# A transformer block's expert stage: raw late weights kept in place, x kept in SBUF, two accumulators in HBM instead of three

## The chip, the cores and the metric

The kernel runs on one core of one Trainium2 chip. The metric is device time in microseconds for one launch. Of the core's engines, TensorE (PE) multiplies matrices, VectorE (DVE) and ScalarE (ACT) work elementwise, GpSimd (POOL) issues the indirect transfers here, and SyncE (SP) issues the plain ones. SBUF is the on-chip memory (128 partitions), PSUM holds matmul results, HBM is the memory outside.

## The reference, cut to what matters

The block is an attention layer, then a layer of experts. Only the second is touched. For 2048 tokens of 256 numbers:

```
x = x + ga * attention(layernorm(x) ...)          # not touched
h = layernorm(x) * (1 + cb) + sb
probs = softmax(h @ router_w.T)                   # 16 experts
top_vals, top_idx = top_k(probs, 4)               # normalised to sum 1 -> comb[n, e]
y[e] = (silu(h @ w_gate[e]) * (h @ w_up[e])) @ w_down[e]      # 256 -> 176 -> 256
routed = sum over e of y[e] * comb[:, e]
shared = sigmoid(h @ sh_gate_w) * ((silu(h @ sh_gate) * (h @ sh_up)) @ sh_down)   # 256 -> 704 -> 256
out = x + gb * (routed + shared)
```

All of it is float32.

## The kernel before, in words

**Precision.** A float32 product is made of matmuls on operands split in two: a high part (the number rounded to the fast matmul type float32r, by a copy on ACT) and a low part (the number less its high part, by a subtraction on DVE). `product` makes three matmuls of such a pair. So each expert's weights are needed as high part (1216 columns of 128 partitions: gate and up, then down) and low part (the first 960 columns). The last 256 columns, down's second half, are laid out so that their high part stands in the first 64 partitions and their low part in the other 64 of the same block.

**Memory.** `w_ex` holds the 16 split experts: 1216 + 960 columns each. The places of experts 7 to 15 are used by other things while the shared experts run (`h2`, `w_sh`, `act_split`, and `stage`, the two buffers through which raw weights come in). `xs` is an HBM array with the token rows grouped by expert and padded to tiles of 128; `acc` are the accumulators in HBM, of 2048 + 128 rows. The 128 rows behind take what padding adds.

**Order of the work.** In the attention stage SP fills the accumulators: of `acc[0]` only the 128 extra rows, `acc[1]` and `acc[2]` whole. After the attention:
- Router and shared experts. 20 steps of up and down matmuls (`up`, `down`), DVE adds their result to `x_acc` four tiles at a time (`evacuate`, semaphore `y_added`). POOL scatters the rows to `xs` by 64 indirect transfers (`scattered`). In between, experts 0 to 6 are loaded, copied and split. SP stores `x_acc`, now x plus the shared part, to `acc[0]` (`store_acc`, `acc_set`), which frees x's place: three stage buffers for raw weights are laid over it (`stage_r`).
- Routed experts: 79 tiles of 128 rows (`NTILE`). Each tile i of one expert: SP loads its rows (`load_xs`, eight buffers), PE transposes them (`turn_h`), ACT and DVE split them (`h_high`, `h_low`), PE makes gate and up (`gate_up`), ACT and DVE the activation, PE transposes and multiplies it by down (`down_r`), DVE weighs the result (`weigh_y`, tile `y_out`, four buffers), and POOL adds its rows to `acc[i % NACC]` by an indirect accumulating transfer (`add_rows`). An add to an accumulator waits until the add before it to the same accumulator has landed (`wait_added`). SP's row load for tile t waits for the add of tile t - 8.
- Late experts 7 to 15. Tile i can have at most expert i, so `gate_up(i)` waits for i + 1 split experts. After the tiles in `late_at` (0, 2, 3, 5, 6, 8, 9, 11, 12) ACT copies one expert's high part, and DVE makes its low part a step later. Their loads stand on SP's queue among the row loads (`late_load`).
- The ending. With all adds landed, the accumulators are loaded in quarters, DVE adds the three (two additions a quarter), and the quarters are stored.

Every engine runs its own program in written order, and waits stand at fixed places of it.

Of the kernel before, what the change touches and what calls it, by code (L numbers as in the profile page):

```python
# [53 lines left out]
NY = 4  # L54
NACC = 3
NCONST = E + E * E + TOPK + NTILE + E
# [25 lines left out]
def build(nc, d):  # L82
    with ExitStack() as ctx:
# [214 lines left out]
        with nc.Block() as block:  # L298
            @block.sync
            def _(sp):  # L300
# [43 lines left out]
                pads = d["pads"]  # L344
                sp.dma_start(acc[0][S:S + P, :], pads[:, 0:HID]).then_inc(filled, 16)
                for b in range(1, NACC):
                    sp.dma_start(acc[b].rearrange("(t p) n -> p t n", p=P), bc(pads[:, 0:HID], 1, NT + 1)).then_inc(filled, 16)
# [777 lines left out]
        with ExitStack() as ff:  # L1125
# [9 lines left out]
            act_split = at("act_split", H2 + 32768 + 8 * SH_COLS, [P, 2, 2, TG], F32R)  # L1135
            stage = at("stage", (NPREX - 1) * EXB, [P, 2, EX_COLS])
            off = max(E * EXB, H2 + 32768 + 8 * SH_COLS + 16 * TG)
            rows = at("rows2", off, [P, NT, ROW])
# [17 lines left out]
            fin_b = at("fin_b", 16384, [P, NT, HID])  # L1156
            fin_c = at("fin_c", 32768, [P, NT, HID])
            y_tmp = ln_mod
            stage_r = x_acc[:].rearrange("p t n -> p (t n)")

# [3 lines left out]
            def scratch(name, shape, dt=F32):  # L1164
# [41 lines left out]
                     "norm_half h2_ready h2_turned h2_high h2T_ready lgT_done lgT_ready lg_turned lg_shifted lg_exp sel_ready rank_done idx_ready "  # L1206
                     "router_done e_ready gate_done up_done silu_done su_done act_high act_low down_done y_step y_added acc_set "
                     "ex_in0 ex_in1 exr_in0 exr_in1 exr_in2 ex_high ex_low scattered h_turned h_high h_split gu_done silu_r_done act_done a_turned a_high a_split "
                     "y_done w_ready y_ready added0 added1 added2 fin_half fin_ready r_step pads_set")
            f = {n: sem("f_" + n, ff) for n in names.split()}  # L1210
            fin_in = [sem(f"fin_in{n}", ff) for n in range(NTG)]
            xs_in = [sem(f"xs_in{b}", ff) for b in range(NXS)]
            G_BANK, U_BANK, Y_BANK = 0, 2, 4
            NGT = NTG * NSH
            late_at = {3 * (k // 2) + 2 * (k % 2): NPREX - 1 + k for k in range(E - NPREX + 1)}
            late_load = {t + NXS + 1: e + 3 for t, e in late_at.items() if e + 3 < E}
            split_at = {6: 0, 9: 1, 12: 2, 15: 3, 18: 4, 20: 5, 22: 6}
# [10 lines left out]

            def stage_of(e):

                if e < NPREX - 1:
                    return stage[:, e % 2, :]
                b = (e - NPREX + 1) % 3
                return stage_r[:, b * EX_COLS:(b + 1) * EX_COLS]

            def stage_sem(e):

                if e < NPREX - 1:
                    return f[f"ex_in{e % 2}"], 16 * (e // 2 + 1)
                k = e - NPREX + 1  # L1240
                return f[f"exr_in{k % 3}"], 16 * (k // 3 + 1)

            with nc.Block() as block:
                @block.sync
                def _(sp):
                    sp.dma_start(w_rt[:].rearrange("p (k n) -> p k n", k=KH), d["w_rt"].rearrange("(k p) n -> p k n", p=P)).then_inc(f["rt_in"], 16)
                    sp.dma_start(sh_raw[:], d["w_sh"]).then_inc(f["sh_in"], 16)
                    sp.dma_start(tri_in[:], d["tri"]).then_inc(f["rt_in"], 16)
                    sp.dma_start(consts[:], d["consts"].partition_broadcast(P)).then_inc(f["rt_in"], 16)

                    def load_expert(e):
                        s_in, n = stage_sem(e)
                        sp.dma_start(stage_of(e), d["w_ex"][e]).then_inc(s_in, 16)

                    def store_acc(n):
                        sp.wait_ge(f["y_added"], n + 1)
                        sp.dma_start(acc[0][n * TG:(n + 1) * TG, :].rearrange("(t p) n -> p t n", p=P),
                                     x_acc[:, n * TPG:(n + 1) * TPG, :]).then_inc(f["acc_set"], 16)

                    def load_xs(t):  # L1260
                        if t >= NXS:
                            wait_added(sp, t - NXS)
                        sp.dma_start(xs_t[:, t % NXS, :], xs[t * P:(t + 1) * P, :]).then_inc(xs_in[t % NXS], 16)

                    sp.wait_ge(f["router_done"], 1)
                    load_expert(0)
                    load_expert(1)
                    for e in range(2, NPREX - 1):
                        sp.wait_ge(f["ex_low"], e - 1)
                        load_expert(e)  # L1270
# [24 lines left out]
                    sp.wait_ge(f["out_stored"], 16 * NTG)  # L1295
# [163 lines left out]
                def _(act):  # L1459
# [43 lines left out]
                    def expert_high(e):  # L1503

                        s_in, n = stage_sem(e)
                        act.wait_ge(s_in, n)
                        if e == NPREX - 1:
                            act.wait_ge(f["ex_low"], e)
                        a.copy(w_ex[:, e, 0:EX_COLS], stage_of(e)).then_inc(f["ex_high"], 1)

# [32 lines left out]
                    for i in range(NTILE):  # L1543
# [5 lines left out]
                        if i in late_at:  # L1549
                            expert_high(late_at[i])  # L1550
                    for t in range(NTILE - NACC, NTILE):
# [5 lines left out]
                def _(pool):  # L1557
# [20 lines left out]

                    pool.wait_ge(f["acc_set"], 16 * NTG)
                    for i in range(NTILE):  # L1580
# [5 lines left out]
                def _(dve):  # L1586
# [153 lines left out]
                    def expert_low(e):  # L1740

                        dve.wait_ge(f["ex_high"], e + 1)
                        both, half = slice(EX_LOW, EX_COLS), slice(P // 2, P)
                        v.tensor_tensor(w_ex[half, e, both], stage_of(e)[half, both], w_ex[half, e, both].bitcast(F32), ALU.subtract)
                        v.tensor_tensor(w_ex[:, e, EX_COLS:], stage_of(e)[:, 0:EX_LOW], w_ex[:, e, 0:EX_LOW].bitcast(F32), ALU.subtract).then_inc(f["ex_low"], 1)

# [75 lines left out]
                    for i in range(NTILE):  # L1822
# [7 lines left out]
                        if i - 1 in late_at:  # L1830
                            expert_low(late_at[i - 1])
# [88 lines left out]
```

## Time and profile before

| | us |
|---|---|
| median of 3 runs | 1312.12 (1308.37 to 1313.27) |
| the profiled execution | 1310.54 |
| its span | 1308.8 |
| mean granted clock of TensorE over the span | 0.956 |
| busy in the span: PE / DVE / ACT / POOL | 1179.3 / 966.2 / 890.6 / 513.1 |

How to read it: times in rows are microseconds from the span's start. A busy engine need not be the one that matters; what counts is read from each stage. The granted clock is the share of full speed that TensorE was given: it has two levels, 0.5 (1.2 GHz) and 1.0 (2.4 GHz), and a mean between them is a mix. A row names line, engine, operation, and output <- input by the program's names. SPq stands for a transfer's issue on SP.

### The profile page before, as it was taken

To read this page: it belongs to the slowest core of one execution; us is meant where nothing else is said; L and a number is where in the kernel's file an instruction comes from. 1 tells how busy PE (TensorE), PEld (TensorE's weight loads), DVE (VectorE), ACT (ScalarE), POOL (GpSimd) and SP (SyncE) were. 2 spreads that over 40 slices of the span, in tenths; PEclk is the share of its full clock that TensorE was granted. 3 is DMA by queue.
4 is the path that set the end of the run, shared out by engine and by line. 5 is a ranking of instruction groups with operands and counts; after the bars stand their busy time and mean duration, and the time that the engine had idled before them with its cause. 6 is when DMAs were issued, how large, how long until landed. Compare 5 with 4: busy or idle time off the path is not lost. (4 is left out here: it accounts for less than half of the span.)

```text
span 1308.8 us, 24464 instructions
## 1 busy us (share of the span) xinstructions
PE 1179.3 (90%) x7525; PEld 1029.3 (79%) x7525; DVE 966.2 (74%) x2582; ACT 890.6 (68%) x3209; POOL 513.1 (39%) x416
## 2 busy tenths in 40 slices
PE   4979999999999999999999999987779956799990
PEld 3868888888888888888888888876468845689890
DVE  7468878787888878787887778765885546677773
ACT  3479999889898998989898898873313323344440
POOL 3123334343333333333433433331027724467661
PEclk8789999999999999999999999998899978899995
DMA  8062111111111111111120000002015546577768
GB/s 295 1 185 71 30 36 30 36 31 35 39 29 36 30 36 32 33 39 29 28 68 2 2 1 2 1 1 81 1 56 173 187 151 143 110 121 126 123 108 269
DMA packets 78864, 91.71 MB, mean 70 GB/s; under 512 B 14417, under 2 KB 72754, under 8 KB 78258
## 3 DMA queue, kind: packets, MB, share of 16 engines
q1 hardware_dynamic: 62034, 68.75, 17.3%
q0 software_dynamic: 14448, 19.31, 8.9%
q10 hardware_dynamic: 2256, 2.10, 0.5%
q8 instruction: 64, 1.05, 0.3%
q14 instruction: 62, 0.51, 0.1%
HBM read 66.63 MB, written 40.66 MB: 82 GB/s over the span
## 5 line engine op out<-in xcount | busy, mean ns | idle before, releaser
L627 ACT ACTIVATE prob<-psum,nmx,rstd_q 128x256 f32<-128x256 f32 (+16 forms) x512 | 242.6, 520 | 0.0
L1081 POOL TENSOR_TENSOR prob<-prob,inv 128x512 f32<-128x512 f32 x64 | 83.1, 1298 | 299.1 <-DVE inv L820 299.1
L400 PE MATMUL psum<-w_split,h_now 128*128 128x512 f32 x384 | 159.8, 416 | 3.9 <-DVE h_now L875 3.9
L1085 POOL TENSOR_TENSOR rstd<-ms_eps,half_const 128x4 f32<-128x4 f32 x64 | 88.3, 1379 | 191.1 <-DVE ms_eps L786 191.1
L1576 POOL DMA_INDIRECT acc<-y_out,xs_t x79 | 124.2, 1572 | 97.1 <-DVE y_out L1813 92.1
L402 PE MATMUL psum<-w_split,h_now 128*128 128x512 f32 x384 | 153.8, 401 | 0.0
L401 PE MATMUL psum<-w_split,h_now 128*128 128x512 f32 x384 | 153.4, 400 | 0.0
L607 ACT ACTIVATE squares<-qk_tok 128x128 f32<-128x128 f32 x512 | 152.1, 305 | 0.7 <-DVE qk_tok L779 0.4
L455 PEld LDWEIGHTS psum<-probT,v_ring 128*128 128x128 f32 x1024 | 119.2, 192 | 13.0 <-ACT probT L649 13.0
L455 PE MATMUL psum<-probT,v_ring 128*128 128x128 f32 x1024 | 126.9, 277 | 0.0
L627 ACT ACTIVATION_READ_ACCUMULATOR prob<-psum,nmx,rstd_q 128x1 f32 x512 | 122.1, 238 | 0.0
L400 PE MATMUL psum<-keys,qT 128*128 128x266 f32 (+15 forms) x256 | 107.8, 421 | 0.0
L440 PE MATMUL psum<-ident,prob 128*128 128x128 f32 (+7 forms) x768 | 104.7, 272 | 1.6 <-DVE prob L823 1.4
L607 ACT ACTIVATION_READ_ACCUMULATOR squares<-qk_tok 128x1 f32 x512 | 99.1, 194 | 0.0
L1569 POOL DMA_INDIRECT xs<-rows,idx x64 | 69.4, 1084 | 72.0 <-DVE idx L1714 52.8
L440 PEld LDWEIGHTS psum<-ident,prob 128*128 128x128 f32 (+7 forms) x768 | 88.8, 134 | 4.8 <-DVE prob L823 1.8
L402 PEld LDWEIGHTS psum<-w_split,h_now 128*128 128x128 f32 x384 | 73.2, 191 | 17.3
L1093 POOL TENSOR_TENSOR rstd<-ms_eps,half_const 128x4 f32<-128x4 f32 x64 | 66.6, 1040 | 51.0 <-DVE ms_eps L788 51.0
L400 PEld LDWEIGHTS psum<-w_split,h_now 128*128 128x128 f32 x384 | 73.7, 192 | 16.0 <-DVE h_now L875 4.1
L649 ACT COPY probT<-psum 128x512 f32<-128x512 f32 x128 | 68.7, 588 | 24.6 <-PE psum L440 24.4
L401 PEld LDWEIGHTS psum<-w_split,h_now 128*128 128x128 f32 x384 | 74.3, 193 | 12.1
L424 PE MATMUL psum<-mask,ident_b 128*128 128x266 bf16 (+15 forms) x256 | 79.5, 311 | 4.7 <-ACT prob L627 2.5
(299 smaller groups left out, 3629.9 us busy)
## 6 DMA issues: line engine op xcount, KB each, us to landing
xs<-in_pads SPq DMA_DIRECT2D x45, 273.0 KB, 3.4
xs_t<-xs SPq DMA_DIRECT2D x79, 136.5 KB, 2.6
x_acc<-in_w_ex SPq DMA_DIRECT2D x9, 608.0 KB, 5.8
w_stage<-in_w_groups SPq DMA_DIRECT2D x48, 96.0 KB, 1.9
acc<-in_pads SPq DMA_DIRECT2D x2, 2176.0 KB, 14.7
stage<-in_w_ex SPq DMA_DIRECT2D x7, 608.0 KB, 4.6
sh_raw<-in_w_sh SPq DMA_DIRECT2D x1, 2304.0 KB, 8.3
x_acc<-in_x SPq DMA_DIRECT2D x2, 1024.0 KB, 7.1
```

Source lines behind the costliest of these rows:

```text
L400: t.matmul(out, lhs[1], rhs[0], start=start, stop=False)
L401: t.matmul(out, lhs[0], rhs[0], start=False, stop=False)
L402: last[0] = t.matmul(out, lhs[0], rhs[1], start=False, stop=stop)
L424: t.matmul(out, ident_b[:], mask[:, i, 0:n], start=True, stop=False)
L440: ins = t.transpose(psum[0:n, t_banks[c], h * P:(h + 1) * P], prob[:, h, lo:lo + n], ident[:])
L455: t.matmul(psum[:, V_BANK, h * P:(h + 1) * P], v_ring[:, c, h * HD:(h + 1) * HD], probT[:, c, h, :], start=False, stop=True, skip_group_ch ...
L607: ins = a.activation(squares[:, h, :], qk_tok[:, m, h, :], ACT.Square, accum_out=ms[:, m, h:h + 1])
L627: ins = a.activation(prob[:, h, lo:hi], psum[:, SC_BANK + h, lo:hi], ACT.Exp, bias=nmx[:, c, h:h + 1], scale=rstd_q[:, h:h + 1], accum_out ...
L1081: g.tensor_tensor(prob[:, heads, at], prob[:, heads, at], bc(inv[:, 0, heads], 2, 2 * P), ALU.mult).then_inc(s["prob_ready"], 1)
L1085: g.tensor_tensor(rstd[:, 0, :], ms_eps[:, 0, :], half_const[:, 0:HG], ALU.pow).then_inc(s["rstd_ready"], 1)
L1569: g.indirect_dma_start(xs[:], bass.IndirectOffsetOnAxis(ap=idx[:, c:c + 1], axis=0), rows[:, i, :], None).then_inc(f["scattered"], 16)
L1576: g.indirect_dma_start(acc[i % NACC][:], bass.IndirectOffsetOnAxis(ap=xs_t[:, i % NXS, ROW - 1:ROW].bitcast(U32), axis=0), y_out[:, i % NY ...
```

## The change

Three things change in the expert stage.

1. x stays in SBUF. `store_acc` and `acc_set` are gone; the routed rows go to two accumulators (`NACC = 2`), both filled whole in the attention stage. At the end these two are loaded, and DVE adds both and `x_acc`.
2. Raw weights of experts 7 to 15 are loaded where their low part will stand (`load_raw`): 960 columns each. The other 256 columns of all nine come by one transfer to a block of their own (`raw_both`). ACT copies from both places (`raw_high`), DVE subtracts in place (`raw_low`).
3. SP's order. After the last shared matmul and the last scatter it loads four tiles' rows, the common block, experts 7 and 8, four more tiles' rows, experts 9 to 15, and then the rows of the other tiles.

```diff
-NACC = 3
+NACC = 2
...
-                sp.dma_start(acc[0][S:S + P, :], pads[:, 0:HID]).then_inc(filled, 16)
-                for b in range(1, NACC):
+                for b in range(NACC):
                     sp.dma_start(acc[b].rearrange("(t p) n -> p t n", p=P), bc(pads[:, 0:HID], 1, NT + 1)).then_inc(filled, 16)
...
+            raw_both = at("raw_both", E * EXB, [P, E - NPREX + 1, HID])
...
-            stage_r = x_acc[:].rearrange("p t n -> p (t n)")
...
-            late_load = {t + NXS + 1: e + 3 for t, e in late_at.items() if e + 3 < E}
...
+                    def load_raw(e):
+
+                        sp.dma_start(w_ex[:, e, EX_COLS:].bitcast(F32), d["w_ex"][e][:, 0:EX_LOW]).then_inc(raw_in[e - NPREX + 1], 16)
...
-                        if e % 2 == 0 and e < 6:
-                            store_acc(e // 2 - 1)
-                    store_acc(2)
-                    store_acc(3)
-                    sp.wait_ge(f["acc_set"], 16 * NTG)
+                    sp.wait_ge(f["down_done"], NGT)
                     sp.wait_ge(f["scattered"], 16 * NT * TOPK)
-                    for t in range(NXS):
+                    for t in range(4):
                         load_xs(t)
-                    for e in range(NPREX - 1, NPREX + 2):
-                        load_expert(e)
+                    sp.wait_ge(f["ex_low"], NPREX - 1)
+                    sp.dma_start(raw_both[:], d["w_ex"][NPREX - 1:E].rearrange("e p n -> p e n")[:, :, EX_LOW:EX_COLS]).then_inc(f["both_in"], 16)
+                    load_raw(NPREX - 1)
+                    load_raw(NPREX)
+                    for t in range(4, NXS):
+                        load_xs(t)
+                    for e in range(NPREX + 1, E):
+                        load_raw(e)
                     for t in range(NXS, NTILE):
                         load_xs(t)
-                        if t in late_load:
-                            sp.wait_ge(f["ex_low"], late_load[t] - 2)
-                            load_expert(late_load[t])
...
-                        sp.dma_start(fin_c[:, n * TPG:(n + 1) * TPG, :], acc[2][n * TG:(n + 1) * TG, :].rearrange("(t p) n -> p t n", p=P)).then_inc(fin_in[n], 16)
...
+                    def raw_high(e):
+
+                        act.wait_ge(raw_in[e - NPREX + 1], 16)
+                        act.wait_ge(f["both_in"], 16)
+                        a.copy(w_ex[:, e, 0:EX_LOW], w_ex[:, e, EX_COLS:].bitcast(F32))
+                        a.copy(w_ex[:, e, EX_LOW:EX_COLS], raw_both[:, e - NPREX + 1, :]).then_inc(f["ex_high"], 1)
...
-                    pool.wait_ge(f["acc_set"], 16 * NTG)
...
+                    def raw_low(e):
+
+                        dve.wait_ge(f["ex_high"], e + 1)
+                        both, half = slice(EX_LOW, EX_COLS), slice(P // 2, P)
+                        v.tensor_tensor(w_ex[half, e, both], raw_both[half, e - NPREX + 1, :], w_ex[half, e, both].bitcast(F32), ALU.subtract)
+                        raw = w_ex[:, e, EX_COLS:].bitcast(F32)
+                        v.tensor_tensor(w_ex[:, e, EX_COLS:], raw, w_ex[:, e, 0:EX_LOW].bitcast(F32), ALU.subtract).then_inc(f["ex_low"], 1)
...
-                        dve.wait_ge(fin_in[n], 48)
+                        dve.wait_ge(fin_in[n], 32)
                         at_n = slice(n * TPG, (n + 1) * TPG)
-                        v.tensor_tensor(fin_b[:, at_n, :], fin_b[:, at_n, :], fin_c[:, at_n, :], ALU.add).then_inc(f["fin_half"], 1)
+                        v.tensor_tensor(fin_b[:, at_n, :], fin_b[:, at_n, :], x_acc[:, at_n, :], ALU.add).then_inc(f["fin_half"], 1)
```

SP's transfers from the last stores of x on, before the change (`stage` and `x_acc` <- `in_w_ex` are raw weights, `acc` <- `x_acc` the stores of x, `xs_t` <- `xs` the rows of a tile):

```order
L1253 DMA stage<-in_w_ex 128x1216 x2
L1257 DMA acc<-x_acc 128x4x256 x2
L1263 DMA xs_t<-xs 128x273 x8
L1253 DMA x_acc<-in_w_ex 128x1216 x3
L1263 DMA xs_t<-xs 128x273 x2
L1253 DMA x_acc<-in_w_ex 128x1216
L1263 DMA xs_t<-xs 128x273 x2
L1253 DMA x_acc<-in_w_ex 128x1216
L1263 DMA xs_t<-xs 128x273
```

The same place on SP after it:

```order
L1237 DMA stage<-in_w_ex 128x1216 x7
L1246 DMA xs_t<-xs 128x273 x4
L1259 DMA raw_both<-in_w_ex 128x9x256
L1241 DMA w_ex<-in_w_ex 128x960 x2
L1246 DMA xs_t<-xs 128x273 x4
L1241 DMA w_ex<-in_w_ex 128x960 x7
L1246 DMA xs_t<-xs 128x273 x71
```

The stores of x are gone, and all nine late experts stand ahead of the rows of tile 8, where before six of them stood among the rows of tiles 9 to 17.

ACT's instructions of the first routed tiles after the change (`hs` is the high part of the rows, `silu_r` the activation, `acs` its high part):

```order
L1509 CAST hs<-psum 128x256 x2
L1516 ACTIVATE silu_r<-psum 128x176
L1509 CAST hs<-psum 128x256
L1516 ACTIVATE silu_r<-psum 128x176
L1523 CAST acs<-psum 128x256
L1493 CAST w_ex<-w_ex 128x960
L1494 CAST w_ex<-raw_both 128x256
L1509 CAST hs<-psum 128x256
```

Two copies stand where one of 1216 columns stood (L1509 of the kernel before); nothing else moved on ACT.

## Rows read from the trace of the kernel before

**Rows 1.** Busy time by stretch: from:to, length, engines (instructions), granted clock, DMA share, GB/s.
```profile
1079.00:1091.00 12.00, 9.79 (x66) 8.68 (x65) 11.37 (x36) 5.49 (x13) 7.12 (x4) 1.00 0.55 110
1091.00:1137.00 46.00, 28.31 (x154) 26.70 (x152) 26.41 (x85) 16.28 (x37) 16.03 (x11) 0.81 0.59 133
1137.00:1277.00 140.00, 135.96 (x933) 124.19 (x930) 103.82 (x433) 59.48 (x185) 98.05 (x64) 1.00 0.73 118
```

**Rows 2.** Waits of 1062 to 1140 us: total us, times, longest.
```profile
ACT w_ex L1509 <- DMA x_acc<-in_w_ex: 19.5, 6, 5.5
```

**Rows 3.** The chain that ended last, 1056 to 1084 us: start, us, what.
```profile
1062.72 2.92 DMA acc<-x_acc
1065.65 0.33 SPq L1263
...
1069.66 6.68 DMA x_acc<-in_w_ex
```

**Rows 4.** POOL's last scatter (timeline), and scatters to landing in 1056 to 1062 us.
```profile
1058.06 0.96 POOL L1569 DMA_INDIRECT xs<-rows,idx  x1 [0.30 <-issue]
...
xs<-rows,idx POOLq DMA_INDIRECT x3, 2.5
```

**Rows 5.** DMA traffic of 1060 to 1080 us in slices of 0.5 us.
```profile
GB/s 0 0 0 0 0 0 0 238 350 348 113 0 0 116 243 262 142 258 315 278 135 181 290 298 385 398 370 397 409 370 418 379 165 49 58 49 39 19 0 0
```

**Rows 6.** ACT's timeline: start, us, instruction, idle before and releaser.
```profile
1074.10 0.37 ACT L1538 CAST acs<-psum 128x256 fp32r<-128x256 f32 x1
1076.36 1.20 ACT L1509 CAST w_ex<-x_acc 128x1216 fp32r<-128x1216 f32 x1 [1.89 <-DMA x_acc<-in_w_ex]
```

**Rows 7.** DVE's timeline: y_out of tiles 0 to 3 and 14, one low part.
```profile
1078.99 0.48 DVE L1813 SCALAR_TENSOR_TENSOR y_out<-psum,w_col,gates 128x256 f32<-128x256 f32 x1
...
1079.94 1.16 DVE L1745 TENSOR_TENSOR w_ex<-x_acc,w_ex 128x960 fp32r<-128x960 f32 x1
...
1082.14 0.48 DVE L1813 SCALAR_TENSOR_TENSOR y_out<-psum,w_col,gates 128x256 f32<-128x256 f32 x1
...
1083.99 0.48 DVE L1813 SCALAR_TENSOR_TENSOR y_out<-psum,w_col,gates 128x256 f32<-128x256 f32 x1
...
1087.13 0.48 DVE L1813 SCALAR_TENSOR_TENSOR y_out<-psum,w_col,gates 128x256 f32<-128x256 f32 x1
...
1136.10 0.47 DVE L1813 SCALAR_TENSOR_TENSOR y_out<-psum,w_col,gates 128x256 f32<-128x256 f32 x1
```

**Rows 8.** Steady tiles on the timeline; adds to landing, 1137-1276 and 1079-1137 us.
```profile
1190.28 1.55 POOL L1576 DMA_INDIRECT acc<-y_out,xs_t  x1 [0.68 <-DVE y_out L1813]
1191.26 0.38 PE L1391 MATMUL psum<-ident,xs_t 128*128 128x128 f32 x2
1191.69 0.47 DVE L1813 SCALAR_TENSOR_TENSOR y_out<-psum,w_col,gates 128x256 f32<-128x256 f32 x1
1192.44 1.56 POOL L1576 DMA_INDIRECT acc<-y_out,xs_t  x1 [0.61 <-DVE y_out L1813]
...
DMA to landing us min/median/max: 3.6/3.9/4.9
...
DMA to landing us min/median/max: 3.8/4.4/6.7
```

**Rows 9.** Waits of 1140 to 1276 us; row loads to landing, 1137 to 1276 us.
```profile
POOL acc L1576 <- DMA acc<-y_out,xs_t: 4.4, 7, 0.7
...
xs_t<-xs SPq DMA_DIRECT2D x58, 136.5 KB, 2.6
```

**Rows 10.** The chain's last two adds: start, us, what.
```profile
1276.84 1.56 POOL acc L1576
...
1278.70 3.68 DMA acc<-y_out,xs_t
```

**Rows 11.** DMA traffic of 1282.4 to 1308.8 us in 40 slices, and its total.
```profile
GB/s 0 37 81 279 380 363 380 365 349 348 346 354 345 349 351 345 349 349 349 348 349 349 348 352 344 351 349 346 349 348 371 383 386 385 385 383 307 351 210 0
DMA packets 8448, 8.39 MB, mean 318 GB/s; under 512 B 256, under 2 KB 8448, under 8 KB 8448
```

More of the change, by code:

```diff
@@ L1156, in build @@
             fin_b = at("fin_b", 16384, [P, NT, HID])
-            fin_c = at("fin_c", 32768, [P, NT, HID])
             y_tmp = ln_mod
-            stage_r = x_acc[:].rearrange("p t n -> p (t n)")
             so = [0]
@@ L1206, in build @@
                      "norm_half h2_ready h2_turned h2_high h2T_ready lgT_done lgT_ready lg_turned lg_shifted lg_exp sel_ready rank_done idx_ready "
-                     "router_done e_ready gate_done up_done silu_done su_done act_high act_low down_done y_step y_added acc_set "
-                     "ex_in0 ex_in1 exr_in0 exr_in1 exr_in2 ex_high ex_low scattered h_turned h_high h_split gu_done silu_r_done act_done a_turned a_high a_split "
-                     "y_done w_ready y_ready added0 added1 added2 fin_half fin_ready r_step pads_set")
+                     "router_done e_ready gate_done up_done silu_done su_done act_high act_low down_done y_step y_added "
+                     "ex_in0 ex_in1 both_in ex_high ex_low scattered h_turned h_high h_split gu_done silu_r_done act_done a_turned a_high a_split "
+                     "y_done w_ready y_ready added0 added1 fin_half fin_ready r_step pads_set")
             f = {n: sem("f_" + n, ff) for n in names.split()}
@@ L1212, in build @@
             xs_in = [sem(f"xs_in{b}", ff) for b in range(NXS)]
+            raw_in = [sem(f"raw_in{e}", ff) for e in range(NPREX - 1, E)]
             G_BANK, U_BANK, Y_BANK = 0, 2, 4
@@ L1227, in wait_added @@
                 eng.wait_ge(f[f"added{t % NACC}"], 16 * (t // NACC + 1))
[L1229 to L1241, printed above, removed]
             with nc.Block() as block:
@@ L1251, in load_expert @@
                     def load_expert(e):
[L1252 to L1258, printed above, removed]
+                        sp.dma_start(stage[:, e % 2, :], d["w_ex"][e]).then_inc(f[f"ex_in{e % 2}"], 16)
+                    def load_raw(e):
+                        sp.dma_start(w_ex[:, e, EX_COLS:].bitcast(F32), d["w_ex"][e][:, 0:EX_LOW]).then_inc(raw_in[e - NPREX + 1], 16)
                     def load_xs(t):
@@ L1503, in expert_high @@
                     def expert_high(e):
[L1505 to L1509, printed above, removed]
+                        act.wait_ge(f[f"ex_in{e % 2}"], 16 * (e // 2 + 1))
+                        a.copy(w_ex[:, e, 0:EX_COLS], stage[:, e % 2, :]).then_inc(f["ex_high"], 1)
+                    def raw_high(e):
[3 more added lines that the diff above has]
+                        a.copy(w_ex[:, e, EX_LOW:EX_COLS], raw_both[:, e - NPREX + 1, :]).then_inc(f["ex_high"], 1)
                     gate(0)
@@ L1549, in _ @@
                         if i in late_at:
-                            expert_high(late_at[i])
+                            raw_high(late_at[i])
                     for t in range(NTILE - NACC, NTILE):
@@ L1743, in expert_low @@
                         both, half = slice(EX_LOW, EX_COLS), slice(P // 2, P)
-                        v.tensor_tensor(w_ex[half, e, both], stage_of(e)[half, both], w_ex[half, e, both].bitcast(F32), ALU.subtract)
-                        v.tensor_tensor(w_ex[:, e, EX_COLS:], stage_of(e)[:, 0:EX_LOW], w_ex[:, e, 0:EX_LOW].bitcast(F32), ALU.subtract).then_inc(f["ex_low"], 1)
+                        v.tensor_tensor(w_ex[half, e, both], stage[half, e % 2, both], w_ex[half, e, both].bitcast(F32), ALU.subtract)
+                        v.tensor_tensor(w_ex[:, e, EX_COLS:], stage[:, e % 2, 0:EX_LOW], w_ex[:, e, 0:EX_LOW].bitcast(F32), ALU.subtract).then_inc(f["ex_low"], 1)
+                    def raw_low(e):
[4 more added lines that the diff above has]
+                        v.tensor_tensor(w_ex[:, e, EX_COLS:], raw, w_ex[:, e, 0:EX_LOW].bitcast(F32), ALU.subtract).then_inc(f["ex_low"], 1)
                     def sh_low(j):
@@ L1830, in _ @@
                         if i - 1 in late_at:
-                            expert_low(late_at[i - 1])
+                            raw_low(late_at[i - 1])
                     weigh_y(NTILE - 1)
                     for n in range(NTG):
-                        dve.wait_ge(fin_in[n], 48)
+                        dve.wait_ge(fin_in[n], 32)
                         at_n = slice(n * TPG, (n + 1) * TPG)
-                        v.tensor_tensor(fin_b[:, at_n, :], fin_b[:, at_n, :], fin_c[:, at_n, :], ALU.add).then_inc(f["fin_half"], 1)
+                        v.tensor_tensor(fin_b[:, at_n, :], fin_b[:, at_n, :], x_acc[:, at_n, :], ALU.add).then_inc(f["fin_half"], 1)
                         dve.wait_ge(f["fin_half"], n + 1)
```

## The prediction

> **What bounds the kernel now.** I began with the busy times over stretches of the routed stage [rows 1]. From 1137 to 1277 us TensorE (PE) is busy for 136 of 140 us at the full granted clock (1.00, that is 2.4 GHz): these tiles are PE-bound. Before that they aren't: from 1091 to 1137 us PE works 28 of 46 us, at a granted 0.81. After the last tile no engine has work but VectorE (DVE), for sums, and the DMA engines are full [rows 11]. So three stretches have slack to win: the entry to the routed stage, the tiles that load late experts, and the ending.
>
> The waits of 1062 to 1140 us name the middle one [rows 2]: ScalarE (ACT) stood 19.5 us in six waits for staged weights of late experts. The program says why: on SP an expert's load stands behind a row load that waits for an add eight tiles back. The chain gives the entry [rows 3]: a store of x that lands 2.92 us after its issue at 1062.72, eight row loads, then an expert's load of 6.68 us.
>
> **Entry.** Removed: the store of x and the wait for it. The rows are scattered earlier: the last scatter is issued at 1058.06 us and a scatter there lands a median 2.5 us later [rows 4], at 1060.6. PE's last shared matmul is earlier than the store too, since DVE's sums on it come between. So SP's first row load goes from 1065.65 to 1060.65: -5.0 us. What is late next is expert 7. Before, 8 row loads and 3 experts, 2.96 MB, moved between 1065.65 and about 1079 us, where the traffic fades [rows 5]: 13.6 us. Now with expert 7 there are 4 row loads (0.56 MB), the common block raw_both (1.18 MB) and its own 0.49 MB: 2.23 MB, by the same rate 10.3 us, landed at 1070.9. ACT is ready for it at 1069.5 (1074.10 + 0.37 [rows 6] less 5.0) and waits 1.4 us, before 1.9. ACT's copy is now two, of 960 and 256 columns. 1216 columns took 1.20 us and 256 take 0.37 [rows 6]; on a straight line 960 take 1.0, the pair 1.35: +0.15 an expert. For this first one it shows; later DVE is the busier and hides it (uncovered: 9 x 0.15 = 1.4 us). The first y_out started 2.63 us after expert 7's copy [rows 6, 7]; now 1070.9 + 2.63 + 0.15 = 1073.7. The next comes 3.15 us later, at 1076.9 instead of 1082.14: **-5.2 us**. Tile 4's rows now queue behind raw_both and two experts (2.86 MB, 13.1 us, 1073.8), and at the steady lead of 0.43 us before y_out of tile 0 [rows 8] PE wants them at 1073.3; two tiles in hand cover half a microsecond, so 0 (0.5 without them). SP's new waits, for the shared stage's last matmul and the seventh expert's low part, are over before the scatters are.
>
> **The nine late experts.** Removed: loads chained to adds. Added: all nine loads issued at once. With the weights there the tiles go at DVE's pace, which a short stretch of before shows [rows 7]: with a low part 3.15 us from y_out to y_out (1083.99 to 1087.13), without one 1.85 (1082.14 to 1083.99). From the second y_out to the fifteenth there are 8 of the first kind and 5 of the second: 8 x 3.15 + 5 x 1.85 = 34.45 us, against 1136.10 - 1082.14 = 53.96 [rows 7]. DVE's two subtractions keep their shapes, 64x256 and 128x960. That the longer works in place is not in the trace: bounds 0 and, were it as slow again, 8 x 1.16 = +9.3 us [rows 7]; I take 0, by the nearest row. One new stall: tile 8's rows can be asked for only when add 0 has landed, 1074.5 + 4.4 [rows 8] = about 1079, behind what is left of 6.7 MB in SP's queue. The last 3.44 MB of experts, at the 390 GB/s of [rows 5], take 8.8 us from about 1076, so the rows land at 1086. By y_outs at 1076.9, 1078.8, 1081.9 and 1085.0, PE wants them at 1084.6 to 1085: +1 us. Together 35.45 against 53.96: **-18.5 us**. At half clock some of it would come back; at full pace with experts, from 1079 to 1091 us, the granted clock was 1.00 [rows 1].
>
> **Two accumulators instead of three.** Add i must wait for add i-2. In the steady stretch adds start 2.16 us apart, each 0.28 after y_out ends, and they land 3.6 / 3.9 / 4.9 us (least, median, most) after their start [rows 8]. Two tiles give 4.32 us; a landing and a wake-up take 3.9 + 0.28 = 4.18. The margin is 0.14 us: a landing over 4.04 delays the add after next, and a mean over 4.04 would make this loop the pace. Behind the waiting add on GpSimd (POOL) stand only later adds. A delay reaches PE by the row loads, which wait for the add eight tiles back. Tile t is transposed 0.43 us before y_out of t-4 starts [rows 8], so there are 8.64 - 0.43 = 8.21 us from y_out of t-8, and 0.48 + 0.28 + 3.9 + 2.6 = 7.26 are used [rows 8, 9]. The slack of 0.95 us covers the longest landing's excess (0.86) once. Bounds: 0, and the 4.4 us that POOL already spends in waits that an add ended, were they all to reach PE [rows 9]. I take **+1.7**, nearer the low end for that slack. At the close the adds have fallen behind and start 1.86 us apart [rows 10]: 3.7 + 0.28 against 3.72 is **+0.3** (0.5 with 3.9).
>
> The steady rows show landings of 3.9 us at 118 GB/s in all [rows 1, 8], and up to 6.7 us where expert loads ran beside them [rows 8]. The Trainium skill, "DMA: Bandwidth & Descriptors", section Latency and other measured facts, has HBM access at 0.2 us on average and 2 us at high load, and calls it the dominant part of a transfer's fixed cost. That speaks against giving up the third accumulator: by it a landing near 3.9 + 1.8 = 5.7 us (an estimate) would pace the loop at 3.0 us a tile. By the rows the steady stretch's load doesn't change, so neither does the landing.
>
> **The ending.** Removed: four loads from the third accumulator, 2.1 MB. x comes from SBUF, and DVE adds as often. Before, 8.39 MB moved in slices that read 344 to 354 GB/s for most of the time [rows 11]: bandwidth-bound. 2.1 MB / 348 GB/s = **-6.0 us**. Bounds: -8, if SP, whose issues stall in this queue, stores sooner too; -4, if the first landing and the last quarter's sums and store, which nothing covers, take more of it.
>
> **Costed at nothing.** The first accumulator's full fill takes the place of one of two others in the attention stage, and a 128 KB write goes. Three stores of x during the shared experts go, which no engine waited for. PE, DVE and POOL keep their order.
>
> **Sum.** -5.2 - 18.5 + 1.7 + 0.3 - 6.0 = -27.7 us. The profiled execution took 1310.54 us (span 1308.8, 1.7 outside it): 1282.8, say 1283. The median of the runs shown, 1312.12, is 1.6 above that execution, so 1283 leans low by about as much. Its own range is 1278 to 1290.
>
> **Rivals.**
> - The burst jams (0.14). 6.7 MB stand in one queue; rows of tiles 4 to 10 come late, landings of 6.7 us [rows 8] spread through adds 0 to 5, and PE, idle, falls to 1.2 GHz, as in part of 1091 to 1137 us [rows 1]. For it: the first expert took 6.68 us. Against: all has landed by 1086. If it keeps 40% of the 18.5 us, 7.4: 1290.
> - The two-accumulator loop becomes the pace (0.12). With a mean landing of 4.4 us, the early median [rows 8], it takes 2.34 us a tile, 0.18 x 64 = +11.5 us on PE's pace, less the 1.7 counted: 1293; at 4.6 us 1299. For it: a margin of 0.14. Against: a median of 3.9.
> - Slower than before (0.05): the same loop under landings that lengthen themselves, because every add then starts right on a landing and meets the row load that this landing releases. Its place is adds 15 to 78, and it decides where (landing + 0.28) / 2 exceeds 2.16 + 27.7 / 64 = 2.59 us, from a mean landing of 4.9 us. At 6.7 us it is 3.49 us a tile, 85 us, less 1.7: 1366. Against it: in such pairs the longest steady landing was 4.9. The skill's rule above is of this direction.
> - The weights were not the limit (0.05): something else holds tiles 1 to 14, such as the subtraction in place, +9.3: 1292.
> - Better than forecast (0.09): the ending gives 8 us, the two accumulators cost nothing, and the first tiles gain 3 us of full clock: 1276.
> - The forecast: 0.55.
>
> **Numbers.** The range 1276 to 1297 leaves out the far half of the loop rival, the slower one and a little below. A measurement of this kernel tells 0.5%, 6.6 us, from no change. Faster means below 1305.5: all but the slower rival and a tail of the loop rival, 0.91. Same 0.04, slower 0.05.
>
> **What would show it.** The first row load issued near 1060.7 us. ACT's waits for weights down from 19.5 us to under 3, in one wait; if more remain, the burst jammed. y_outs 3.15 and 1.85 us apart up to the fifteenth, near 1112; gaps over 4 there mean rows or clock. Steady adds 2.16 us apart, with POOL waiting often but shortly on adds; gaps of 2.3 and more with PE waiting for xs_t mean the loop. From the last landing to the span's end 20.4 instead of 26.4 us. I am wrong if the fifteenth y_out is over 5 us from 1112, or the steady tiles are over 2.25 us apart.

## The result

| us | before | after |
|---|---|---|
| median of 7 runs | 1312.12 (1308.37 to 1313.44) | 1303.71 (1300.18 to 1308.54) |
| profiled execution | 1310.54 | 1300.78 |
| its span | 1308.8 | 1299.0 |
| mean granted clock | 0.956 | 0.964 |

The ratio is 0.9938, with a 95% interval of 0.9915 to 0.9961. The change gained 8.4 us (0.6%) where 29 us were forecast (1283), and the time is outside the range, 6.7 us above its upper end. The sign was right. The size was wrong.

Cut at the points that the forecast used, the two profiled executions differ so:

| stage, us | before | after | difference | forecast |
|---|---|---|---|---|
| start to second y_out | 1082.14 | 1077.05 | -5.1 | -5.2 |
| second y_out to fifteenth | 53.96 | 39.75 | -14.2 | -18.5 |
| fifteenth y_out to last landing | 146.28 | 161.57 | +15.3 | +2.0 |
| last landing to the end | 26.4 | 20.6 | -5.8 | -6.0 |
| span | 1308.8 | 1299.0 | -9.8 | -27.7 |

Two stages came as forecast. The late experts gave 4.3 us less, and the steady stretch cost 13.3 us more.

### The profile page after: what moved, and what is told of

The parts are those of the page before. It is cut to its first block and busy times, and to the rows that moved or that the text cites. A ratio compares the mean times of both kernels' runs of the same rounds, so it can differ in the third digit from the quotient of the medians.

```text
span 1299.0 us, 24473 instructions
## 1 busy us (share of the span) xinstructions
PE 1178.2 (91%) x7525; PEld 1022.9 (79%) x7525; DVE 962.3 (74%) x2582; ACT 891.5 (69%) x3218; POOL 513.0 (39%) x416
## 5 line engine op out<-in xcount | busy, mean ns | idle before, releaser
L1554 POOL DMA_INDIRECT xs<-rows,idx x64 | 69.4, 1084 | 72.0 <-DVE idx L1698 52.8
## 6 DMA issues: line engine op xcount, KB each, us to landing
acc<-in_pads SPq DMA_DIRECT2D x2, 2176.0 KB, 14.2
```

What stands on the lines that cost most here:

```text
L1554: g.indirect_dma_start(xs[:], bass.IndirectOffsetOnAxis(ap=idx[:, c:c + 1], axis=0), rows[:, i, :], None).then_inc(f["scattered"], 16)
```

## The profile after

**Entry.** SP's timeline shows the first row load at 1060.60 us, where 1060.65 was forecast, and the seven late loads issued together in 3.62 us:

```profile
1060.60 1.76 SPq L1246 DMA_DIRECT2D xs_t<-xs  x4
...
1062.41 0.43 SPq L1259 DMA_DIRECT2D raw_both<-in_w_ex  x1
...
1067.93 3.62 SPq L1241 DMA_DIRECT2D w_ex<-in_w_ex  x7
```

ACT's timeline, to be read beside [rows 6], has the copy in two parts. The last bracket of the first is the idle time before it:

```profile
1071.18 0.99 ACT L1493 CAST w_ex<-w_ex 128x960 fp32r<-128x960 f32 x1 [1.46 <-DMA w_ex<-in_w_ex]
1072.08 0.40 ACT L1494 CAST w_ex<-raw_both 128x256 fp32r<-128x256 f32 x1
```

The waits of 1055 to 1140 us answer [rows 2]. ACT's 19.5 us in six waits became 1.5 us in one, so the burst did not jam. What stands out beside it is PE waiting for a low part. Before, such waits were 7.0 us in two; here the weights are there and 4.2 us remain:

```profile
ACT w_ex L1493 <- DMA w_ex<-in_w_ex: 1.5, 1, 1.5
...
PE psum L1219 <- DVE w_ex L1737: 4.2, 2, 2.3
```

**Late experts.** Up to tile 11 the y_outs stand 3.14 and 1.85 us apart, as forecast (once 2.48, where PE waited for the rows of tile 8). Then come 4.96 and 5.69 us. DVE's timeline, in the form of [rows 7], with the in-place low parts:

```profile
1102.08 0.47 DVE L1805 SCALAR_TENSOR_TENSOR y_out<-psum,w_col,gates 128x256 f32<-128x256 f32 x1
1103.93 0.47 DVE L1805 SCALAR_TENSOR_TENSOR y_out<-psum,w_col,gates 128x256 f32<-128x256 f32 x1
...
1104.87 1.16 DVE L1737 TENSOR_TENSOR w_ex<-w_ex 128x960 fp32r<-128x960 f32 x1
...
1108.89 0.48 DVE L1805 SCALAR_TENSOR_TENSOR y_out<-psum,w_col,gates 128x256 f32<-128x256 f32 x1 [0.24 <-PE psum L1419]
...
1109.84 1.16 DVE L1737 TENSOR_TENSOR w_ex<-w_ex 128x960 fp32r<-128x960 f32 x1
...
1114.58 0.48 DVE L1805 SCALAR_TENSOR_TENSOR y_out<-psum,w_col,gates 128x256 f32<-128x256 f32 x1
```

and PE's, right behind each of the two subtractions, with its idle time:

```profile
1106.17 0.42 PE L1219 MATMUL psum<-w_ex,hs 128*128 x1 [2.30 <-DVE w_ex L1737]
...
1111.14 0.66 PE L1219 MATMUL psum<-w_ex,hs 128*128 x1 [1.86 <-DVE w_ex L1737]
```

The subtraction in place takes 1.16 us, as it did from a buffer. But the last two experts are split only just ahead of the tiles that need them: by `late_at` an expert is split 7 tiles ahead at first (expert 7 after tile 0) and 3 at the end (expert 15 after tile 12). DVE and PE then work one after the other instead of side by side. The clock fell behind PE's first such wait: for 6.8 us from 1107.3 the granted clock was 0.5 (1.2 GHz), and over 1091 to 1114 it is 0.85. Busy time by stretch, columns as in [rows 1]:

```profile
1079.00:1091.00 12.00, 9.18 (x61) 7.96 (x61) 10.99 (x35) 7.07 (x19) 6.79 (x5) 1.00 0.70 147
1091.00:1114.00 23.00, 16.93 (x101) 15.31 (x101) 18.46 (x58) 10.86 (x28) 11.77 (x8) 0.85 0.60 97
...
1137.00:1267.00 130.00, 119.32 (x796) 106.13 (x795) 85.27 (x368) 50.77 (x159) 82.07 (x53) 1.00 0.68 110
```

**Steady tiles.** In the last row PE is busy 119.3 of 130 us at the full granted clock, 92%. Before it was 136.0 of 140, 97% [rows 1]. These tiles are no longer PE-bound. The waits of 1137 to 1267 us name what is in the way. POOL's waits for an add to land were 4.4 us in 7 before [rows 9]. Now they are 34.7 us in 25. The second line is the longer of PE's two for rows:

```profile
POOL acc L1561 <- DMA acc<-y_out,xs_t: 34.7, 25, 1.8
...
PEld psum L1372 <- DMA xs_t<-xs: 2.3, 6, 0.6
```

PE's waits for rows look small (its other line has 1.0 us in 3), but more hangs on them. By the semaphore events 10 of the transpositions of tiles 20 to 76 start 0.04 us behind the landing of their rows (before 3 do). PE is idle for 1.1 us right before these ten and 6.2 us right behind them, 7.3 of its 11.7 idle us between tiles 20 and 76 (before 2.9 in all). So late adds reach PE by the row loads, which wait for the add eight tiles back. The buffers of y_out hold nothing up: each of its tiles from 20 to 77 starts at least 2.2 us behind the landing of the add four tiles back. That the adds set the pace is shown by the experiments below.

POOL's timeline, to be read beside [rows 8], shows the form. Adds go in pairs, mostly 1.86 to 1.92 us apart within one (the first transfer's own 1.56 and 0.3) and mostly 2.5 to 3.4 from one pair to the next:

```profile
1187.15 1.55 POOL L1561 DMA_INDIRECT acc<-y_out,xs_t  x1 [1.10 <-DMA acc<-y_out,xs_t]
1189.04 1.56 POOL L1561 DMA_INDIRECT acc<-y_out,xs_t  x1 [0.34 <-issue]
1192.27 1.55 POOL L1561 DMA_INDIRECT acc<-y_out,xs_t  x1 [1.67 <-DMA acc<-y_out,xs_t]
1194.13 1.56 POOL L1561 DMA_INDIRECT acc<-y_out,xs_t  x1 [0.30 <-issue]
```

The chain that ended last (start, us, what) tells why. Between a landing and the add that it lets go lie 0.02 + 0.02 + 0.69 = 0.73 us:

```profile
1265.88 3.67 DMA acc<-y_out,xs_t
1269.56 0.02 issue
1269.58 0.02 POOLq L1225
1269.60 0.69 issue
1270.29 3.61 DMA acc<-y_out,xs_t
...
1280.05 13.09 DMA fin_b<-acc
```

The recorded semaphore events say how many: in after 46 of 77 adds start 0.73 us behind the landing that they wait for, and 5 behind their y_out, by 0.28; 23 of the others start right behind the add before them. Before, 70 of 76 started 0.28 us behind y_out and none behind a landing. The forecast had taken the 0.28 for a landing too. Line 1225 is the wait in `wait_added`: POOL has it as an instruction of its own, ahead of the transfer.

**Ending.** DMA traffic of 1278 to 1299 us, to be read beside [rows 11]: 2.1 MB less, and in the full slices again mostly 343 to 359 GB/s.

```profile
GB/s 0 0 12 43 238 289 384 390 369 361 355 359 351 343 345 347 347 357 349 345 343 349 347 347 357 345 351 382 392 377 392 386 378 394 258 191 349 349 111 0
DMA packets 6337, 6.29 MB, mean 300 GB/s; under 512 B 193, under 2 KB 6337, under 8 KB 6337
```

## The experiments

In the tables, "adds" is the time from the fifteenth y_out to the last landing, "late" that from the second y_out to the fifteenth, both of the profiled execution. Ratios are to the kernel before, run beside each on the same chip (its median was 1311.40 us beside e1 to e4 and 1313.92 beside e5, e6, e7 and e9). Landing is the mean time from an add's start to its landing over adds 16 to 76, from the recorded semaphore events.

| kernel | late | adds | end | landing | median | ratio [95%] |
|---|---|---|---|---|---|---|
| before | 53.96 | 146.28 | 26.4 | 3.92 | 1312.12 | |
| after | 39.75 | 161.57 | 20.6 | 3.96 | 1303.71 | 0.9938 [0.9915, 0.9961] |
| e1_three_acc | 40.69 | 149.15 | 28.2 | 3.96 | 1306.47 | 0.9958 [0.9937, 0.9980] |
| e2_wait_order | 40.73 | 156.06 | 20.7 | 4.06 | 1297.53 | 0.9890 [0.9840, 0.9940] |
| e3_early_splits | 36.16 | 162.40 | 20.6 | 3.99 | 1300.30 | 0.9923 [0.9896, 0.9950] |
| e4_before_two | 52.24 | 161.44 | 20.1 | 4.02 | 1317.04 | 1.0063 [1.0040, 1.0087] |
| e7_three_wait2 | 41.60 | 163.06 | 28.3 | 4.01 | 1311.94 | 0.9985 [0.9965, 1.0005] |
| e6_three_latefill_early | 35.87 | 147.31 | 28.2 | 4.00 | 1296.60 | 0.9884 [0.9847, 0.9920] |
| e9_ring9 | 38.91 | 162.16 | 20.7 | 4.04 | 1304.16 | 0.9939 [0.9914, 0.9963] |
| e5_order_early_ring9 | 35.73 | 149.77 | 20.7 | 4.05 | 1284.66 | 0.9786 [0.9755, 0.9818] |

**Two accumulators alone, in the kernel before: e4_before_two.** The third load and its sum go too.

```diff
-NACC = 3
+NACC = 2
...
-    sp.dma_start(fin_c[...], acc[2][...]).then_inc(fin_in[n], 16)
...
-    dve.wait_ge(fin_in[n], 48)
+    dve.wait_ge(fin_in[n], 32)
...
-    v.tensor_tensor(fin_b, fin_b, fin_c, ALU.add).then_inc(f["fin_half"], 1)
-    dve.wait_ge(f["fin_half"], n + 1)
```

> The kernel before with two accumulators alone: acc[0] still starts with x, the ending loads two arrays and makes one sum a quarter. Theory A: the adds' loop costs 13 to 16 us after tile 14, the ending gives back 6 us of traffic and 1.2 of a sum: 1310.5 + 15 - 7 = about 1318 us, 0.5 to 0.7% slower. My forecast's size of that term (2 us) would make it 1305. Rival B would leave it at 1303 to 1305 too.

The stretch of adds took 161.44 us, as in after, and the whole 1317.04, slower than before by 0.6%, interval 0.40 to 0.87%. So this part alone loses more in the loop (15.2 us) than its ending gives back (6.2 us). The waits of 1137 to 1276 us are those of after:

```profile
POOL acc L1575 <- DMA acc<-y_out,xs_t: 36.2, 27, 2.3
```

**Three accumulators in the kernel after: e1_three_acc.**

```diff
-NACC = 2
+NACC = 3
...
+    sp.dma_start(fin_c[...], acc[2][...]).then_inc(fin_in[n], 16)
...
-    dve.wait_ge(fin_in[n], 32)
+    dve.wait_ge(fin_in[n], 48)
...
+    v.tensor_tensor(fin_c, fin_c, x_acc, ALU.add)     # then fin_a += fin_b, fin_a += fin_c
```

> The changed kernel with a third accumulator again (NACC = 3), x still in SBUF, so the ending loads three arrays and makes three sums a quarter. My forecast had the adds' loop 2 us dearer with two accumulators; the trace says 15 (first add after tile 14 to the last landing: 161.6 us from y_out of tile 14, before 146.3). Theory A (waiting for the second-last add is the pace): that stretch goes back to about 147 us, the ending grows from 20.6 to about 27.5 us (2.1 MB more and a sum more), together some 8 us faster than the changed kernel: about 1293 us beside its 1301. Rival B (the steady tiles are slower for another reason, such as where the rows or weights lie): the stretch stays at 160, and the time is about 1308.

The adds' stretch fell to 149.15 us, 12.4 of the 15.3 back. POOL's waits for landings in 1137 to 1250 us nearly vanish:

```profile
POOL acc L1563 <- DMA acc<-y_out,xs_t: 3.3, 5, 0.9
```

Yet the kernel as a whole was no faster than after: 1306.47. The ending costs 7.6 us more, and 7.6 us were lost far ahead of the routed stage, which no theory had; 7.2 of them are still there at the second y_out. In before and in after SP fills two accumulators whole in the attention stage (before also 128 rows of the first), and here three. SP's timeline there, first of before:

```profile
72.40 2.67 SPq L347 DMA_DIRECT2D acc<-in_pads  x2
...
83.95 1.76 SPq L303 DMA_DIRECT2D w_stage<-in_w_groups  x1
```

then of e1_three_acc:

```profile
71.59 14.64 SPq L346 DMA_DIRECT2D acc<-in_pads  x3
...
93.81 1.21 SPq L303 DMA_DIRECT2D w_stage<-in_w_groups  x1
```

The issues of the three fills took 0.68, 2.00 and 11.87 us. The third held up SP's queue, the staged weights behind it were asked for 9.9 us later than in before, and DVE waited for the loads there. Its waits of 66 to 110 us in e1_three_acc:

```profile
DVE o_gated L851 <- DMA o_stage<-in_w_out: 10.5, 1, 10.5
```

Before it was one wait of 2.7 us. The first row load went from 1060.60 to 1069.3 us. Part of that hold-up is there without the third fill: in after the small fill of `xs` behind the two took 10.17 us to issue. The third fill makes it longer.

**The two waits of an add exchanged: e2_wait_order.**

```diff
-    pool.wait_ge(f["y_ready"], i + 1)
     if i >= NACC:
         wait_added(pool, i - NACC)
+    pool.wait_ge(f["y_ready"], i + 1)
```

> The changed kernel with the two waits of an add in the other order: first for the landing of the second-last add, then for y_out. In the trace of the changed kernel a landing that ends the wait is followed by the add's start 0.73 us later, while y_out's end is followed by it after 0.28. Theory A1 (the 0.45 us more belongs to which of the two waits stands in an instruction of its own, ahead of the transfer, and the transfer carries the other): the landing now wakes the add after about 0.28, two tiles need 3.97 + 0.28 = 4.25 us, below PE's 4.32, and the stretch from tile 14 to the last landing falls from 161.6 to 148 to 151 us: about 1288 to 1291. Rival A2 (0.73 us is what a landing takes to reach this engine, whatever the order): nothing moves, 1301.

The order of the two lines is all that differs, and it is worth 5.5 us in this stretch (156.06 against 161.57), where theory A1 had 10.6 to 13.6; the rival A2, that nothing moves, is out. By the semaphore events 19 adds start behind the landing that they wait for, now by 0.27 us instead of 0.73. But 48 start behind their y_out, and now by 0.74 instead of 0.28: most adds wait for y_out again, so the loop is no longer behind most of the time. The chain shows the 0.69 us gone to that side:

```profile
1265.01 0.44 DVE y_out L1805
1265.45 0.02 issue
1265.47 0.02 POOLq L1560
1265.49 0.69 issue
1266.18 1.03 POOL acc L1561
```

So 0.69 us belongs to the wait that stands in its own instruction, whichever it is. The forecast's slack for row loads of 0.95 us loses 0.46 by this, and PE waits more for rows: 6.6 us in 1140 to 1260 where after has 3.3, in its two lines together. That of its weight loads, 2.3 us in after:

```profile
PEld psum L1372 <- DMA xs_t<-xs: 3.7, 4, 1.4
```

**Experts split as early as they can be: e3_early_splits.** One split after each of tiles 0 to 8.

```diff
-late_at = {3 * (k // 2) + 2 * (k % 2): NPREX - 1 + k for k in range(E - NPREX + 1)}
+late_at = {k: NPREX - 1 + k for k in range(E - NPREX + 1)}
```

> The changed kernel with the late experts split after tiles 0 to 8, one after each, instead of after 0, 2, 3, 5, 6, 8, 9, 11, 12. Theory C (tiles 12 and 13 took 4.96 and 5.69 us because expert 14 and 15 are split only one step before PE needs them, so that DVE and PE take turns, and the clock falls): y_out 1 to y_out 14 falls from 39.75 us to 9 (less one) x 3.15 + 5 x 2.16 = 36, 3.5 to 4.5 us faster: about 1297. Rival D (the gaps came from landings or row loads in the wake of the burst): the gaps of about 5 us stay near tiles 12 and 13, and the time is unchanged. Rival E: the weights of experts 9 to 12 aren't there so early, ACT waits for them, and the gain is lost in the first tiles.

The late experts took 36.16 us, where the forecast had 35.45. No two y_outs there are over 3.2 us apart. DVE's timeline at the place of the 4.96 and 5.69 us:

```profile
1101.13 0.47 DVE L1805 SCALAR_TENSOR_TENSOR y_out<-psum,w_col,gates 128x256 f32<-128x256 f32 x1
1104.27 0.47 DVE L1805 SCALAR_TENSOR_TENSOR y_out<-psum,w_col,gates 128x256 f32<-128x256 f32 x1
1106.13 0.47 DVE L1805 SCALAR_TENSOR_TENSOR y_out<-psum,w_col,gates 128x256 f32<-128x256 f32 x1
1108.27 0.47 DVE L1805 SCALAR_TENSOR_TENSOR y_out<-psum,w_col,gates 128x256 f32<-128x256 f32 x1
```

The granted clock, too, stayed at 1.00 from 1071 us to the end of the tiles. The stretch shows the gain of 3.6 us. By the medians it is 3.4 us, but the two ratios' intervals overlap, so the total alone would not have told it.

**Number of arrays or distance of the wait: e7_three_wait2.** Three accumulators as in e1, the third filled at step 20 of SP's attention loop, and each add still waits for the add two back.

```diff
+    if e == 20:
+        sp.dma_start(acc[2]..., pads...).then_inc(filled, 16)
...
-    if i >= NACC:
-        wait_added(pool, i - NACC)
+    if i >= 2:
+        wait_added(pool, i - 2)
```

> Three accumulator arrays as in the third-accumulator run, but each add waits for the landing of the second-last add, as with two arrays. The third array's fill is moved to step 20 of the attention stage. Theory A (the distance of the wait is what costs, not the number of arrays): y_out of tile 14 to the last landing takes 158 to 163 us, as in the changed kernel (161.6), not 149 as with three arrays and the wait for the third-last. Rival F (two arrays cost because adds to the same rows meet in memory): it stays at 149. Theory G (the whole fill of a third array stalls SP's queue and held the attention stage up by 7.6 us in that run): with the fill later the first row load is issued at 1061 to 1063 us, not at 1069. Time 1300.8 + 7 (ending) = 1308.

With three arrays and the wait at distance two the stretch took 163.06 us: it is the distance that costs, and not the number of arrays. (Twice in this stretch the granted clock fell to 0.5, for 3.4 us each; even with half of that time taken off, it is far from e1's 149.15.) The waits of 1137 to 1250 us, where e1 had 3.3:

```profile
POOL acc L1565 <- DMA acc<-y_out,xs_t: 27.8, 17, 3.5
```

With the fill later, the first row load was issued at 1061.0 us, so e1's loss in the attention stage came from the place of the fill.

**Three accumulators, late fill, early splits: e6_three_latefill_early.** The edits of e1 and e3 and the fill of e7.

> Three accumulators with the wait for the third-last, the third's fill at step 20 of the attention stage, and the late experts split after tiles 0 to 8. Theories A, G and C add: against the changed kernel's 1300.8 to 1303.7, -12.4 (loop), +7.5 (ending with a third array and a third sum), -3.6 (splits): 1292 to 1295. If G is wrong (the fill costs wherever it stands): 1300.

Both stretches are near the forecast's paces (35.87 and 147.31 us). What remains against e5 below is the ending, 28.2 us instead of 20.7, and 3.3 us at the entry (second y_out at 1081.44 against 1078.17). This last is no more than the scatter from execution to execution: e6 and e7 run the same program up to the late experts, and the second y_out stands at 1081.44 and at 1077.26. In after, e2, e3 and e9, also alike up to there, it stands at 1077.05 to 1079.79. So three accumulators give more in the loop than the third load and the third sum cost: beside e3, with two and the same splits, 15.1 us against 7.6. (The medians lie nearer, 1296.60 and 1300.30, and their intervals overlap.)

**Nine row buffers alone: e9_ring9.** The three buffers that lie behind them in memory move by some 1.1 KB to make room.

```diff
-NXS = 8
+NXS = 9
```

> The changed kernel with nine buffers of rows instead of eight, nothing else. Theory A (the adds' loop itself, 3.97 us landing + 0.73 us wake-up over two tiles = 2.35 us, is the pace): one more buffer gives row loads 2.2 us more slack but not the adds, at most 1 or 2 us: 1299 to 1303. Rival H (the adds are late but it is the row loads behind them, with too little slack, that stop PE): the stretch from tile 14 falls to about 150 us, 1291.

Nothing moved: 162.16 us in the stretch and 1304.16 in all. The reuse of row buffers isn't what paces after, which was rival H. POOL still waited on landings, 26.4 us in 1137 to 1250:

```profile
POOL acc L1561 <- DMA acc<-y_out,xs_t: 26.4, 20, 1.9
```

**All three repairs: e5_order_early_ring9.** The edits of e2, e3 and e9.

> Two accumulators, the waits of an add in the other order (landing wakes it after 0.27 us, y_out after 0.74), the late experts split after tiles 0 to 8, and nine buffers of rows. In the run with the order alone the stretch from tile 14 fell only from 161.6 to 156.1 us. Theory H2: there the loop was at (4.06 + 0.27) / 2 = 2.17 us, PE's pace, but y_out's wake-up of 0.74 took 0.46 of the 0.95 us of slack of the row loads, so PE stopped for rows; nine buffers give it back, and the stretch falls to 145 to 150 us. With the splits' 3.6: 1303.7 - 13 - 3.6 = about 1287. Rival: the spread of the landings (3.7 to 5.6 us) keeps the loop above PE's pace whatever the ring: 1294.

Late experts took 35.73 us, adds 149.77, the ending 20.7: 1284.66 us in all, 2.1% below before, interval 1.8 to 2.5%, and near the 1283 forecast for the change itself. It beats both kernels. POOL still waits on landings, but PE waits little for rows (the line below, and 1.1 us before its weight loads). Waits of 1137 to 1250 us:

```profile
PE psum L1372 <- DMA xs_t<-xs: 0.7, 1, 0.7
...
POOL acc L1561 <- DMA acc<-y_out,xs_t: 24.8, 26, 2.4
```

The chain now has one step of 0.27 us between a landing and the next add:

```profile
1255.78 3.83 DMA acc<-y_out,xs_t
1259.61 0.27 issue
1259.88 3.79 DMA acc<-y_out,xs_t
```

and PE is through the steady tiles, some 937 of its instructions, in 149 us, where after took 161. Busy time of that stretch, columns as in [rows 1], first in e5_order_early_ring9:

```profile
1114.00:1263.00 149.00, 136.93 (x938) 124.93 (x936) 101.01 (x435) 59.62 (x186) 101.81 (x66) 0.99 0.74 116
```

then in after:

```profile
1117.00:1278.00 161.00, 140.70 (x937) 124.87 (x935) 101.50 (x435) 59.51 (x186) 101.17 (x65) 0.99 0.67 106
```

The wait order alone gave 5.5 us of this stretch, the ninth buffer alone nothing, both (with early splits, which alone left it at 162.40) 11.8. So the ninth buffer is worth something only with the order: the order shortens the loop and takes the 0.46 us from the row loads' slack, and the ninth buffer gives them a tile more. That early splits have no part in the 11.8 once the order is changed is likely but not shown, as no run has the order and nine buffers alone.

## Why the prediction was wrong

- **Entry: right in what held it back; the size is within the scatter.** First row load at 1060.60 for 1060.65, ACT's wait 1.46 for 1.4, the first y_out 1073.91 for 1073.7, the second 1077.05 for 1076.9. The point argued there, that nothing but the store of x held SP back, is borne out. The match to 0.2 us is partly luck: in after, e2, e3 and e9, alike up to there, the second y_out stands at 1077.05 to 1079.79 us, 1078.7 in the mean, and in before and e4, whose entry is that of before, at 1082.14 and 1079.99. By these means the entry gave some 2.3 us, not 5.1.
- **Late experts: right in mechanism, 4.3 us short.** The waits went as forecast, the pace was 3.14 and 1.85 for 3.15 and 1.85, the subtraction in place cost nothing, and the stall on row loads was 0.62 us for 1. (Two misses offset each other in that stall: add 0 landed 7.4 us behind its start, at 1082.09, where 4.4 had been taken; but the last weights had landed at 1082.91 and not near 1086, and the rows of tile 8 came in 2.1 us.) What failed is "with the weights there the tiles go at DVE's pace", for all thirteen. The pace was read where the split ran several tiles ahead of its use. The planned places of the splits let that lead shrink, and tiles 12 and 13 paid 1.81 + 2.54 us over the 3.15 each that the sum has for a tile with a low part, the second partly at half clock. e3 moves the places and has 36.16 us. The splits' lead over the tile that needs them, 7 tiles falling to 3, was in the table `late_at` and could have been worked out.
- **Two accumulators: the failed step.** It stands as "a landing and a wake-up take 3.9 + 0.28 = 4.18. The margin is 0.14 us". The landing was right: the mean was 3.96. The wake-up was 0.73, not 0.28. 0.28 is what DVE's y_out takes to start an add, and no add of before started off a landing, so its trace could not price that. The seven waits of 4.4 us that [rows 9] put down to a landing each end 0.28 us behind a y_out, and the landing waited for had come 2.4 to 3.3 us before that add's start: by the semaphore events they weren't waits for a landing at all. The forecast took the nearest row for another kind of wait and gave no other end for it. With 0.73 the loop is over PE's pace. Of a pair only the first add's landing counts, since the second lands while the first one's successor is being issued. Over adds 20 to 76 those first ones took 4.07 us in the mean, so (4.07 + 0.73) / 2 = 2.40 us a tile against 2.16. For the 64 tiles that is +15.4; the stretch measured +15.3. The steady adds were in fact 2.46 us apart in after and 2.24 before, so the match is partly luck: tiles before lost a little too. The 0.95 us of slack on the row loads covers a late add, not a slower pace. Of the forecast's two signs of being wrong this was the one that came: over 2.25 us from one steady tile to the next. The other, the fifteenth y_out over 5 us from 1112, was missed by 0.2 (1116.80).
- **The loop rival was the right mechanism.** It was given 0.12 and 1293 to 1299 us. It looked for its cause in longer landings. e2 (the order) and e7 (the distance) show that it was the wake-up and the distance of two.
- **The other rivals.** The burst didn't jam: one wait of 1.5 us. Landings didn't lengthen themselves: 3.92 before, 3.96 after, and 4.07 even for the first adds of the pairs, nearly all of which a landing had just let go. The weights were the limit: 19.5 us of waits went and 14.2 us came out. The Trainium skill's figure of 2 us for HBM access at high load ("DMA: Bandwidth & Descriptors", Latency and other measured facts), from which the forecast worked out an estimate of 5.7 us a landing, had the direction of the outcome but not its cause: the mean landing of adds 16 to 76 is at most 4.06 us in every run here.
- **Ending: right.** 20.6 us for 20.4.
- **The chances.** The loop's margin was 0.14 us in 4.32, and each 0.1 us of loop beyond it costs 0.05 us a tile, 3.2 us over 64. Both ends given for this term, 0 and 4.4 us, came from waits of a kernel whose loop had a whole tile to spare. They were no bounds for one where the loop is the pace, and the range should have reached to the loop rival's far end and beyond.

What stays open: why a wait in an instruction of its own costs 0.46 us more than one that the transfer carries (nothing in the trace divides the 0.69 us); whether e2's edit would change anything in before, where adds wait for y_out alone (no run has it); and what the other 4.4 us of PE's idle time wait for.

## What to carry to other kernels

When a ring of n buffers is cut to n-1, write its loop as (duration + wake-up) / (n-1) and set it against the pace, with the wake-up read from an instruction that was let go by the same kind of event, or bounded if there is none. A margin of a few per cent there isn't one: at the next size down the loop, and not the engine, is the likeliest pace. And where an engine splits or prepares data ahead of a consumer, work out the lead for the last items too, not only for the first.

## What the runs showed of the hardware

- An indirect transfer with two waits on GpSimd: the one written right ahead of it shows up as an instruction of its own, and the transfer starts 0.73 us after that event. The other is carried by the transfer, which starts 0.27 us after it. Exchanging the two lines exchanged the two figures: landing 0.73 and y_out 0.28, then landing 0.27 and y_out 0.74. In e5_order_early_ring9 it is 37 landings at 0.27 and 9 y_outs at 0.74.
- Three whole fills of 2.2 MB one after another on one queue took 0.68, 2.00 and 11.87 us to issue (e1_three_acc). Two had taken 2.74 together in after, and there it was the small transfer behind them that took 10.17.
- An accumulating transfer of 128 rows of 1 KB landed in 3.9 to 4.1 us in the mean at 104 to 118 GB/s in all, whether it went to one of two or of three arrays. Among the late experts' loads the first of them took 7.4 us in after.
